# A later table's one-hot look-up widened by one tile, and reordered work around the grams of an embedding tower

**Trace summary.** One profiled execution on the slowest core, in us unless ns is written; L12 is line 12 of the kernel. 1 busy time (PEld: TensorE's weight loads), 2 busy tenths in 40 slices (PEclk: granted clock), 3 DMA queues, 4 the chain that ended last, 5 costly groups with the idle time before them and its releaser, 6 DMA issues.

```text
span 101.4 us, 2506 instructions
## 1 busy us (share of the span) xinstructions
PE 95.7 (94%) x1007; PEld 83.4 (82%) x1007; DVE 63.6 (63%) x131; ACT 52.3 (52%) x88; POOL 60.6 (60%) x67
## 2 busy tenths in 40 slices
PE   5998999999999999999999999979998799998992
PEld 5944888888888888899989999969997699957980
DVE  2299999899799998997599443132121225285211
ACT  3496599977967977772833421312221404363030
POOL 2777777778777777787777777777777700000000
DMA  3899989988786599622652124352343310000000
GB/s 45 328 385 398 332 251 320 277 305 304 192 254 259 125 419 373 151 57 72 181 118 63 52 57 123 126 123 63 92 158 88 95 26 0 6 0 0 6 0 1
DMA packets 8749, 15.78 MB, mean 156 GB/s; under 512 B 3881, under 2 KB 4905, under 8 KB 8738
## 3 DMA queue, kind: packets, MB, share of 16 engines
q1 hardware_dynamic: 6310, 10.85, 32.1%
q0 software_dynamic: 1920, 3.94, 14.7%
q10 hardware_dynamic: 508, 0.84, 2.8%
HBM read 14.54 MB, written 1.08 MB: 154 GB/s over the span
## 4 chain that ended last, share of the span: by engine, by line
PE 80%; DMA 7%; DVE 6%; ACT 2%; ACTq 2%; issue 1%
PE bank_a L370 14%; PE bank_a L372 13%; PE bank_a L412 13%; PE bank_m L454 8%; PE bank_m L370 7%; PE bank_m L372 6%; PE bank_t L389 6%; PE bank_m L468 5%; DMA grams<-raws 4%; DVE hot_dve L600 3%; DMA id_rows<-in_onehot_ids 3%; PE bank_m L444 2%; PE bank_t L477 2%; ACTq L259 1%; DVE table_lo L610 1%; PE bank_a L422 1%
## 5 line engine op out<-in xcount | busy, mean ns | idle before, releaser
L325 POOL DMA_INDIRECT x<-in_table,ids_sb x60 | 59.9, 998 | 19.5 <-issue 17.4
L600 DVE TENSOR_SCALAR hot_dve<-id_rows,row_id 128x1024 fp32r<-128x1024 int16 (+3 forms) x63 | 32.7, 572 | 4.1 <-DMA id_rows<-in_onehot_ids 2.9
L370 PE MATMUL bank_a<-hot_dve,table_hi 128*128 128x512 f32 x52 | 20.7, 398 | 0.3 <-DVE table_lo L610 0.3
L372 PE MATMUL bank_a<-hot_dve,table_lo 128*128 128x512 f32 x52 | 20.3, 390 | 0.0
L610 DVE TENSOR_TENSOR table_lo<-raws,table_hi 128x512 fp32r<-128x512 f32 (+3 forms) x23 | 15.5, 693 | 1.0 <-ACT table_hi L763 0.9
L763 ACT CAST table_hi<-raws 128x1024 fp32r<-128x1024 f32 (+1 forms) x11 | 12.3, 1115 | 2.1 <-DMA raws<-in_table 2.1
L454 PE MATMUL bank_m<-raws,w1p_sb 128*128 128x128 f32 x96 | 12.5, 277 | 0.5 <-ACT raws L793 0.5
L454 PEld LDWEIGHTS bank_m<-raws,w1p_sb 128*128 128x128 f32 x96 | 11.5, 192 | 0.9 <-DVE raws L656 0.7
L370 PEld LDWEIGHTS bank_a<-hot_dve,table_hi 128*128 128x128 f32 x52 | 9.8, 188 | 3.0 <-issue 1.1
L370 PE MATMUL bank_m<-hot_dve,table_hi 128*128 128x384 f32 (+2 forms) x35 | 11.6, 343 | 0.0
L372 PEld LDWEIGHTS bank_a<-hot_dve,table_lo 128*128 128x128 f32 x52 | 9.8, 188 | 1.9
(11 more groups left out here) (58 smaller groups left out, 108.0 us busy)
## 6 DMA issues: line engine op xcount, KB each, us to landing
raws<-in_table SPq DMA_DIRECT2D x8, 512.0 KB, 5.6
raws<-in_table SPq DMA_DIRECT2D x3, 640.0 KB, 4.3
x<-in_table,ids_sb POOLq DMA_INDIRECT x60, 3.9
id_rows<-in_onehot_ids SPq DMA_DIRECT2D x3, 256.0 KB, 6.3
w1p_sb<-in_w_pairs SPq DMA_DIRECT2D x1, 768.0 KB
grams<-raws ACTq DMA_DIRECT2D x6, 87.8 KB
grams<-raws SPq DMA_DIRECT2D x6, 87.8 KB
whole<-in_table SPq DMA_DIRECT2D x2, 256.0 KB, 4.2
```

Of the source, the lines that this page charges most:

```text
L325: pool.indirect_dma_start(x[t % 2][:, s - min(K_OF[t % 2::2]), :], None, tables[f][:, :], bass.IndirectOffsetOnAxis(ap=ids_sb[:, t, f:f + ...
L370: pe.matmul(to, table_hi[(k - 1) % TABLE_RING][:, cols], hot[:, i * width:(i + 1) * width], start=(c == 0), stop=False)
L372: mm = pe.matmul(to, table_lo[(k - 1) % TABLE_RING][:, cols], hot[:, i * width:(i + 1) * width], start=False, stop=(c == CHUNKS[u] - 1))
L600: dve.tensor_scalar(hot_dve[n % RING_DVE][:, 0:width], id_rows[u][:, :], row_id[CHUNKS[u]][:, c:c + 1], None, ALU.is_equal).then_inc(hot_d ...
```

**Old kernel.**

- time, median of 3 runs: 102.11 us (102.02 to 103.33)
- the profiled execution's own time: 103.21 us
- its span in the profile: 101.4 us
- PE busy: 95.7 us (94%)
- DVE busy: 63.6 us (63%)
- ACT busy: 52.3 us (52%)
- POOL busy: 60.6 us (60%), 60 gathers of 998 ns
- chain that ended last: PE 80%, DMA 7%, DVE 6%, ACT 2%, ACTq 2%, issue 1%

**Reference program.**

```python
e = jnp.stack([tbl_0[ids[:, 0]], tbl_1[ids[:, 1]], ..., tbl_25[ids[:, 25]]], axis=1)   # (512, 26, 128)
combined = jnp.concatenate([e, dense_x[:, None, :]], axis=1)                            # (512, 27, 128)
interact = jnp.einsum('bfd,bgd->bfg', combined, combined)
z = interact[:, _TRIU_I, _TRIU_J]                                                       # (512, 351), k=1
h = jnp.concatenate([z, r_dense_x], axis=1)
h = jnp.maximum(h @ W_top1 + b_top1, 0.0)      # 479 -> 512
h = jnp.maximum(h @ W_top2 + b_top2, 0.0)      # 512 -> 256
y = h @ W_top3                                 # 256 -> 1
```

**Modification.** The last unit (feature 7, ten one-hot chunks) is looked up for tiles 1 to 3, where it was looked up for tiles 2 and 3 and gathered for tiles 0 and 1. So there are 59 gathers. Both of tile 2's first two groups of transposes stand ahead of tile 1's grams, and the last group of tile 2 stands between the two halves of layer 2 of tile 0. Tile 3's grams are handed on bank by bank, and SyncE issues six of the nine loads of tile 2's pairs, ScalarE three, after a move of tile 3's first group. One piece of layer 1's dense part of tile 3 stands behind `turn_pairs`, DVE and ACT have swapped the halves of `move_zt`, and the second table's matmuls wait for the first half of its low part only.

```diff
@@ -22,7 +22,7 @@
 
 
 UNITS = [((1, 8), 0), ((9, 10), 0), ((18, 19), 0), ((20, 22), 0), ((25,), 0),
-         ((0,), 1), ((2,), 1), ((7,), 2)]
+         ((0,), 1), ((2,), 1), ((7,), 1)]
 FRONT = sum(first == 0 for _, first in UNITS)
 
 CHUNKS = [8, 8, 8, 8, 8, 10, 10, 10]
@@ -54,7 +54,7 @@
 
 
 BOTH = [t < LAST for t in range(TILES)]
-PIECES = [[(q, q + 1) for q in range(QUADS)] if BOTH[t] else [(0, 2), (2, 3), (3, 4)] for t in range(TILES)]
+PIECES = [[(q, q + 1) for q in range(QUADS)] for t in range(TILES)]
 PIECES_READY = [sum(len(p) for p in PIECES[:t]) for t in range(TILES + 1)]
 
 MOVED = [sum(len(p) // (1 + both) for p, both in zip(PIECES[:t], BOTH)) for t in range(TILES + 1)]
@@ -62,7 +62,7 @@
 J = 3
 NI = SLOTS // J
 
-BY_SP = range(4, NI)
+BY_SP = range(3, NI)
 
 
 HEIGHTS = [2, 5, 8, 11, 14, 18, 20, 24, 26]
@@ -163,6 +163,7 @@
         gram_cleared = sem("gram_cleared")
         hi_ready = sem("hi_ready")
         lo_ready = sem("lo_ready")
+        half_ready = sem("half_ready")
         distance_ready = sem("distance_ready")
         hot_dve_ready, hot_act_ready = sem("hot_dve_ready"), sem("hot_act_ready")
         hot_dve_used, hot_act_used = sem("hot_dve_used"), sem("hot_act_used")
@@ -363,7 +364,10 @@
                                            start=(c == 0), stop=False)
                             continue
                         begin = 0 if k > 0 else CHUNKS[0] // 2
-                        if c == begin:
+                        if k == 1 and c == 0:
+
+                            pe.wait_ge(half_ready, 1)
+                        if c == (begin if k != 1 else CHUNKS[0] // 2):
 
                             pe.wait_ge(lo_ready, SPLITS.index(k) + 1)
                         cols = slice((c - begin) * DIM, (c - begin + 1) * DIM)
@@ -506,15 +510,14 @@
             turn_groups(1, range(2, GROUPS[1]))
             look_up(6, range(CHUNKS[6]))
             look_up(7, range(CHUNKS[7]))
-            turn_groups(2, range(0, 1))
+            turn_groups(2, range(0, 2))
 
             grams(1)
-            turn_groups(2, range(1, 2))
             layer_1(0, True)
             turn_groups(2, range(2, GROUPS[2] - 1))
             layer_2(0, 0)
+            turn_groups(2, range(GROUPS[2] - 1, GROUPS[2]))
             layer_2(0, 1)
-            turn_groups(2, range(GROUPS[2] - 1, GROUPS[2]))
 
             grams(2)
             layer_1(1, True)
@@ -533,9 +536,10 @@
             grams(3)
             layer_3(0, LAST)
             fold()
-            for n in range(C1):
+            for n in range(C1 - 1):
                 layer_1_dense(3, n)
             turn_pairs()
+            layer_1_dense(3, C1 - 1)
             layer_1(3, False)
             for half in range(2):
                 for m in range(C2):
@@ -611,6 +615,8 @@
                                          table_hi[(k - 1) % TABLE_RING].bitcast(F32)[:, cols], ALU.subtract)
                 if part == parts - 1:
                     rest.then_inc(lo_ready, 1)
+                elif k == 1:
+                    rest.then_inc(half_ready, 1)
 
             def unit_and_tables(u, a, b):
 
@@ -652,8 +658,8 @@
                                 ).then_inc(y_done, 1)
 
             def move_zt():
-                dve.wait_ge(zt_ready, 1)
-                dve.tensor_copy(zt[LAST % 2][:, 0:2, :, :], bank_a[0:PLACES, 2, 0:2 * J * R]).then_inc(zt_dve, 1)
+                dve.wait_ge(zt_ready, 2)
+                dve.tensor_copy(zt[LAST % 2][:, 2:4, :, :], bank_a[0:PLACES, 3, 0:2 * J * R]).then_inc(zt_dve, 1)
 
             def some_pairs():
                 dve.wait_ge(fold_ready, 1)
@@ -705,10 +711,9 @@
             make_hot(6, range(3, 9))
             make_hot(7, range(0, 10))
             clear_pads()
-            move_groups(dve, copy, xt_dve, 2, range(0, 1))
+            move_groups(dve, copy, xt_dve, 2, range(0, 2))
 
             move_both(dve, copy, gram_dve, 1, (0, 2))
-            move_groups(dve, copy, xt_dve, 2, range(1, 2))
             move_h1(0)
             move_groups(dve, copy, xt_dve, 2, range(2, GROUPS[2] - 1))
             move_h2(0)
@@ -789,8 +794,8 @@
                 act.activation(h2[:, 1, t, :], layer_2_bank(t, 1), ACT.Relu, bias=b2_sb[:, 1:2]).then_inc(h2_act, 1)
 
             def move_zt():
-                act.wait_ge(zt_ready, 2)
-                act.copy(zt[LAST % 2][:, 2:4, :, :], bank_a[0:PLACES, 3, 0:2 * J * R]).then_inc(zt_act, 1)
+                act.wait_ge(zt_ready, 1)
+                act.copy(zt[LAST % 2][:, 0:2, :, :], bank_a[0:PLACES, 2, 0:2 * J * R]).then_inc(zt_act, 1)
 
             def other_pairs():
                 act.wait_ge(fold_ready, 2)
@@ -840,11 +845,10 @@
             move_groups(act, copy, xt_act, 1, range(2, GROUPS[1]))
             move_look_ups(6)
             move_look_ups(7)
-            move_groups(act, copy, xt_act, 2, range(0, 1))
+            move_groups(act, copy, xt_act, 2, range(0, 2))
 
             move_both(act, copy, gram_act, 1, (1, 3))
             store_grams(act, 1, (2, 3))
-            move_groups(act, copy, xt_act, 2, range(1, 2))
             move_h1(0)
             move_groups(act, copy, xt_act, 2, range(2, GROUPS[2] - 1))
             move_h2(0)
@@ -853,8 +857,8 @@
             move_both(act, copy, gram_act, 2, (1, 3))
             store_grams(act, 2, (2, 3))
             move_h1(1)
+            move_groups(act, copy, xt_act, 3, range(0, 1))
             load_pairs(act, 2, reversed(range(BY_SP[0])))
-            move_groups(act, copy, xt_act, 3, range(0, 1))
             move_h2(1)
             move_groups(act, copy, xt_act, 3, range(1, 3))
             move_h1(2)
```

**After the run.** New time over old: 1.0064, so slower.

The changed kernel took 103.33 us (median of 20 runs, 102.27 to 104.15) against 102.69 us of the kernel before (20 runs, 101.85 to 103.77). The ratio is 1.0064, with a 95% interval of 1.0038 to 1.0090: a small slowdown of about 0.66 us, well within 2%. The profiled executions took 104.00 and 103.21 us, both above the median of their kernel, with spans of 102.2 and 101.4 us, so the two traces differ by 0.8 us.

The account below looks back on a forecast made before the run. TensorE, busy 94% of the span, was taken to bound the kernel nearly everywhere until tile 2's pairs return from DRAM. Terms 1.1 - 0.1 + 0.2 - 0.3 - 0.45 + 0.35 - 0.5 = +0.3 us gave 102.4 us, range 101.3 to 103.4.

Parts of the forecast that it names:

- the main term: Unit 7's twenty matmuls, 384 columns wide instead of 256, at 0.17 us instead of 0.12 each: plus 1.1 us.
- the start: Start of the kernel, where the second table's matmuls begin: TensorE loses its wait of 0.28 us, counted as minus 0.3.
- a wait behind the look-up: Tile 1's grams wait for ScalarE's move of unit 7's look-up; eight transposes cover about 0.9 us: plus 0.2 us with hand-offs.
- the tail: Ahead of the fold, finer moves of tile 3's grams give minus 0.3 us; the dense piece hides 0.2 more: minus 0.5.
- a reordered group of transposes: Ahead of tile 2's grams, the second half of layer 2 hides 0.45 us of the 0.65 us wait.
- a sixth load on SyncE: Tile 2's pairs' loads: a sixth SyncE issue of 0.38 us delays the last one; plus 0.35 us added.
- The gather that was saved: Unit 7, tile 1: one transpose goes with the gather, minus 0.1 us; GpSimd's saved microsecond lies off the chain.
- Tile 2's grams, forecast to start 0.5 us later: Ahead of the DRAM round trip of tile 2's pairs: its grams start about 0.5 us later than before.
- the earlier group move of ScalarE: Ahead of the loads of tile 2's pairs: it removes an idle microsecond, but the loads bind anyway.
- The 0.26 us that the forecast read as TensorE held by the loads: Behind tile 2's grams, at 80.67: TensorE was held 0.26 us by the pairs' loads in the kernel before.
- the forecast's way to a faster kernel: With one gather less queued, tile 2's store and loads return a microsecond sooner, so ScalarE's removed wait counts: 101.3 us.
- The dense piece behind the turned pairs: In the tail, layer 1's dense piece of tile 3 behind the turned pairs hides 0.2 us more.

**Why the sum came out near, and which of its terms were wrong.**

The kernel became 0.66 us slower, where 0.3 us was forecast. The direction, the range and the main term were right. Five smaller terms were mis-sized. By the traces, the forecast was 1.1 us too hopeful in three of them (the start, a wait behind the look-up, the tail) and 0.6 us too pessimistic in two (a reordered group of transposes, a sixth load on SyncE). That the sum came out near is in part luck: these misses cancelled by half.

**The main cause: the wider look-up costs TensorE more than the reordering gives back.** The last table's twenty matmuls have 384 columns instead of 256, which was priced at 1.1 us. In the traces they take 3.47 us instead of 2.40, from the first to the transposes behind them: 1.07 us more. TensorE's granted clock was full (2.4 GHz) in both stretches. The Trainium skill, "TensorE: Matmul & The Clock Gate", section "Back-to-back issue gap", gives the isolated gap of one warm matmul, without its weight load, as the columns divided by 2.4 GHz plus 2.5 ns, which makes 1.07 us of this step, by estimate. The trace agrees for the step, while each matmul (0.120 us for 256 columns, 0.173 us for 384) took some 11 ns more than that formula. The Trainium skill's sustained figures in the same section, 81 ns at 128 columns and 131 ns at 512 for a stream with weight loads, are not borne out here: 173 ns at 384 columns already exceed them, and the measurement decides. The gather that was saved brought 0.11 us of a transpose, as forecast, and GpSimd's own time nothing. With only the table widened and all else as before, the kernel took 105.01 us, 1.0259 of before, and its way from tile 0's to tile 2's grams was 1.71 us longer; the rest of the timed 2.7 us is not in its trace and stays open. With that table looked up narrowly again and all other edits kept, the same way was 1.15 us shorter than in the changed kernel, and the kernel took 102.29 us, 0.9987 of before.

**The wait for the look-up's move was forecast at 0.2 us and cost 0.39 us.** Tile 1's grams need the move of unit 7's result by ScalarE, which they did not need before. With only the table widened in the old order TensorE stood idle for 0.69 us ahead of them; the second group of transposes, 0.44 us of work that has to be done anyway, fills most of that and leaves 0.26 us. But the group added 0.51 us in front of these grams and took only 0.38 us away from the stage behind them, so that the group and the wait together cost 0.51 + 0.26 - 0.38 = 0.39 us. This edit gains nothing by itself. It hides what the wider look-up would cost.

**The last group of transposes between the halves of layer 2 was forecast at -0.45 us and gave -0.73 us.** The stage from tile 1's to tile 2's grams fell from 10.88 to 9.76 us, of which 0.38 us is the group that moved out of it. With the last group put back behind both halves the stage grew by 0.73 us and the kernel to 104.18 us, 1.0146 of before. The forecast had the right mechanism and counted too little of the wait: the half of layer 2 put in between lasts 0.99 us from its first matmul to the grams, more than the wait of 0.65 us, and the whole wait disappeared. Tile 2's grams, forecast to start 0.5 us later than before, started 0.83 us later.

**The failed step at the start: "the start loses its wait of 0.28 us".** TensorE did start the second table 0.63 us earlier. But the one-hot matrices and gathers that it needs some 6 to 13 us later come no earlier, and it waits there instead: tile 0's grams started 0.22 us later than before in this pair of traces. With the old wait put back the time was the same within the interval (1.0076 against 1.0064), and over eight traces the grams started at 43.05 us on average without and 43.32 us with the early start. Why it is 0.27 us later and not equal isn't shown; the five traces with the early start scatter by 0.7 us among themselves.

**The sixth load on SyncE was forecast at +0.35 us and cost 0.1 us or less.** The issue price of 0.38 us was right, but the load that lands last is not the one issued last, so the first additional issue was hidden. With five loads on SyncE instead of six, layer 1 of tile 2 started 3.74 us after the first issue instead of 3.84; with nine it started 0.83 us later, and the kernel took 1.0159 of before. The whole round trip was 0.03 us longer in the changed kernel's trace than before. That the earlier group move of ScalarE would bring nothing, since the loads bind, was right: TensorE's wait for ScalarE shrank from 1.15 to 0.17 us, and its wait for the loads grew from nothing to 1.03 us. The 0.26 us that the forecast read as TensorE held by the loads stood in the row of its weight loads; its matmuls, delayed by ScalarE, did not wait for them before. That one gather less would bring the loads back a microsecond sooner, the forecast's way to a faster kernel, did not show either: from tile 2's grams to layer 1 it was 12.43 us before and 12.46 us after, and 11.50 us in a kernel with all 60 gathers.

**The failed step in the tail: -0.5 us forecast, -0.1 us measured.** The forecast took the 0.65 us shown at the weight load of the fold, the first step that turns tile 3's pairs on chip, as a wait for VectorE that the finer pieces could shorten. It is idle time of the weight path, under matmuls of layer 3 that keep TensorE itself occupied to the same moment: the matmul row of the fold shows no wait in either trace. VectorE's copies did end earlier, 0.51 us before the fold (at 91.27 us) where it was 0.12 us (at 90.80 us), and still tile 3's grams and the fold stand 4.94 us apart with three pieces and with four. The dense piece behind the turned pairs, together with the swapped halves of `move_zt`, gave 0.10 us of the 0.2 us counted; no run separates the two.

By these terms the two traces differ by 1.07 - 0.11 + 0.39 + 0.22 - 0.73 + 0.03 - 0.10 = +0.77 us, which is the 0.8 us between their spans. The 0.22 of the start and the 0.03 of the round trip are differences of this one pair and smaller than what these stages scatter.

**What to carry to other kernels.**

On an engine that is busy nearly all the time, price a change first by the columns it adds there, and expect a reordering to give back only real waits: look for them in the row of the matmul, not of its weight load. A gain early in the kernel is worth something only if what is needed next also comes earlier. When a producer becomes a new dependency of a stage, put unavoidable work between the two, which turns the wait into work already owed.

**What the runs showed of the hardware that had not been expected.**

The round trip of tile 2's pairs through DRAM scattered more than most of these edits moved. From tile 2's grams to layer 1 of tile 2 it took between 11.50 and 12.46 us. Nearly all of the scatter lies in the store. In the chains of the eight traces it takes 3.30 to 4.28 us (4.28 before, 4.24 in the changed kernel, 3.30 in the one with unit 7 narrow), with the same four transfers of 87.8 KB, and the round trip less the store is 8.12 to 8.31 us in seven of them and 9.05 us in the one with nine loads on SyncE. The Trainium skill, "DMA: Bandwidth & Descriptors", section "Anatomy of one DMA — SWDGE (gpsimd) path", gives about 2.0 us of fixed cost plus the bytes at 436 GB/s for a DMA issued by GpSimd. Carried over to these four, which SyncE and ScalarE issue, that is 2.8 us together, by estimate. The loads landed 1.64 to 2.12 us after their issue, near the fixed part; the store took 0.5 to 1.5 us more than the estimate, and the measurement decides. Gathers run beside it in each of these traces; that they cause the scatter wasn't tried.
